# Expert stage of a vision-transformer block: order of register reads and weighing, and how the first matrices are placed

### What does this kernel compute?

```python
def _moe(tokens, router_w, w1, b1, w2, b2):
    logits = tokens.astype(jnp.float32) @ router_w.astype(jnp.float32).T
    probs = jax.nn.softmax(logits, axis=-1)
    rw, re = jax.lax.top_k(probs, TOP_K)                 # TOP_K = 2
    rw = rw / jnp.maximum(rw.sum(-1, keepdims=True), 1e-12)
    combine = jnp.zeros((N, E), tokens.dtype).at[jnp.arange(N)[:, None], re].set(rw)
    out = tokens
    for e in range(E):                                   # E = 8
        h = jax.nn.gelu(tokens @ w1[e] + b1[e], approximate=False)
        y = h @ w2[e] + b2[e]
        out = out + combine[:, e:e + 1] * y
    return out
```

### What does the change do?

The first matrices of the first 36 steps come into their buffer by two DMA transfers a step, issued by SyncE's queue, instead of by two ScalarE copies; the later 36 steps keep the copies. In the second product TensorE reads both expert numbers before it waits, and waits for the two halves of the preceding sum one by one. VectorE weighs the preceding step before it takes the low halves of Gelu, instead of after. Declarations are left out below.

```diff
@@ -411,6 +411,11 @@
                         experts.load(sp, 0, n)
                     sp.wait_ge(q_mm, 2 * NB)
                     experts.load_b2(sp)
+                if is_last(i, j, -1):
+                    sp.wait_ge(o_mm, 2 * NB)
+                    for n in range(2):
+                        experts.load_w1(sp, 0, n)
+
             schedule(sp, turn)
 
             def end(m, e, most):
@@ -1481,6 +1486,19 @@
             sp.dma_start(x_in[:, j, halves(h), :], records[bass.ds(first, HALF)].rearrange("(p c) n -> p c n", p=P))\
                 .then_inc(x_loaded[j], 16)
 
+    def load_w1(sp, i, j):
+
+        o = j % 2
+        if isinstance(i, int) and i == 0:
+            sp.wait_ge(w_lo_done, E)
+        wait(sp, h_mm, 2 * own(i, j, -2))
+        sp.sem_inc(apart, 1)
+        for h in range(2):
+            e = expert(sp, i, j, h)
+            sp.dma_start(w1_sb[:, o, h, :].bitcast(F32),
+                         every[:, 0, bass.ds(e, 1), :].rearrange("p a n -> p (a n)").bitcast(F32))\
+                .then_inc(w1_loaded[o], 16)
+
     def load_partial(sp, i, j):
 
 
@@ -1526,6 +1544,8 @@
             if isinstance(i, int) and i == TURNS // 2 - 1 and j == 0:
                 sp.wait_ge(table_ready, 5)
                 sp.wait_ge(pads_stored, 16 * (3 + 3 * LISTS))
+            if lives(i, j, 2) and not is_second(*at(i, j, 2), second):
+                load_w1(sp, *at(i, j, 2))
             if lives(i, j, STEPS):
                 load(sp, *at(i, j, STEPS), second)
             if isinstance(i, int) and i == 0 and j == STEPS - 1:
@@ -1541,10 +1561,13 @@
             sp.wait_ge(written[j], WRITES * TURNS)
 
     def tensor(pe):
-        def first(i, j):
+        def first(i, j, second):
 
             o = j % 2
-            pe.wait_ge(w1_here, 2 * own(i, j))
+            if is_second(i, j, second):
+                pe.wait_ge(w1_here, 2 * own(i, j, -NA))
+            else:
+                pe.wait_ge(w1_loaded[o], 16 * own(i, j) + 16 * (1 - o))
             pe.wait_ge(x_hi_done, 2 * own(i, j))
             pe.wait_ge(x_lo_done, 2 * own(i, j))
 
@@ -1564,11 +1587,12 @@
         def second(i, j):
 
             o = j % 2
+            of = [expert(pe, i, j, half) for half in range(2)]
             pe.wait_ge(g_lo_done, 2 * own(i, j))
-
-            wait(pe, y_full_done, 2 * own(i, j, -1))
             for half in range(2):
-                e = expert(pe, i, j, half)
+                e = of[half]
+                if lives(i, j, -1):
+                    pe.wait_ge(y_full_done, 2 * own(i, j, -1) - 1 + half)
                 for c in range(HC * half, HC * half + HC):
                     dst = pair[2][:, c // 2, (c % 2) * D:(c % 2) * D + D]
                     n = 0
@@ -1583,14 +1607,14 @@
 
         transposes(pe, 0, 1)
         pe.wait_ge(placed, NB + 1)
-        first(0, 0)
+        first(0, 0, False)
         pe.wait_ge(w_lo_done, 2 * E)
 
-        def turn(i, j, _):
+        def turn(i, j, latter):
             if lives(i, j, 2):
                 transposes(pe, *at(i, j, 2))
             if lives(i, j, 1):
-                first(*at(i, j, 1))
+                first(*at(i, j, 1), latter)
             second(i, j)
 
         schedule(pe, turn)
@@ -1598,7 +1622,7 @@
     def scalar(act):
         def take_w1(i, j):
 
-            wait(act, h_mm, 2 * own(i, j, -2))
+            act.wait_ge(h_mm, 2 * own(i, j, -2))
             act.sem_inc(apart, 1)
             for h in range(2):
                 e = expert(act, i, j, h)
@@ -1636,9 +1660,6 @@
 
         act.activation(warm[:, :], b1_sb[:, 0, 0:1], ACT.Gelu)
         high_x(act, 0, 1)
-        act.wait_ge(w_lo_done, E)
-        take_w1(0, 0)
-        take_w1(0, 1)
         gelu(0, 0)
         high_g(0, 0)
         act.wait_ge(w_lo_done, 2 * E)
@@ -1647,7 +1668,8 @@
         def turn(i, j, second):
             if lives(i, j, 2):
                 high_x(act, *at(i, j, 2))
-                take_w1(*at(i, j, 2))
+                if is_second(*at(i, j, 2), second):
+                    take_w1(*at(i, j, 2))
             if lives(i, j, 1):
                 gelu(*at(i, j, 1))
                 high_g(*at(i, j, 1))
@@ -1714,11 +1736,11 @@
                 add_b2(*at(i, j, -1))
             if lives(i, j, 2):
                 low_x(dve, *at(i, j, 2))
+            if lives(i, j, -1):
+                weigh(*at(i, j, -1), second)
             if lives(i, j, 1):
                 low_g(*at(i, j, 1))
                 take_share(*at(i, j, 1), second)
-            if lives(i, j, -1):
-                weigh(*at(i, j, -1), second)
             if isinstance(i, int) and i == 0 and j == 2:
                 second_places()
 
```

More of the change, by code:

```diff
@@ L77 @@
 Tokens = namedtuple("Tokens", "sync tensor scalar vector gpsimd")
-Experts = namedtuple("Experts", Tokens._fields + ("high_weights", "low_weights", "load", "load_b2", "transposes",
+Experts = namedtuple("Experts", Tokens._fields + ("high_weights", "low_weights", "load", "load_w1", "load_b2", "transposes",
                                                   "high_x", "low_x"))
@@ L1400, in phase2 @@
     x_loaded = [sem(f"records_in{n}") for n in range(STEPS)]
-    w1_here = sem("w1_here")
+    w1_loaded, w1_here = [sem(f"w1_in{n}") for n in range(2)], sem("w1_here")
     partial_loaded = [sem(f"partial_in{n}") for n in range(STEPS)]
@@ L1746, in gpsimd @@
         schedule(pool, turn)
-    return Experts(sync, tensor, scalar, vector, gpsimd, high_weights, low_weights, load, load_b2, transposes, high_x,
+    return Experts(sync, tensor, scalar, vector, gpsimd, high_weights, low_weights, load, load_w1, load_b2, transposes, high_x,
                    low_x)
```

### What did one profiled run look like?

One profiled execution on the slowest core, in us unless ns is written; L12 is line 12 of the kernel. 1 busy time (PEld: TensorE's weight loads), 2 busy tenths in 40 slices (PEclk: granted clock), 3 DMA queues, 4 the chain that ended last, 5 costly groups with the idle time before them and its releaser, 6 DMA issues. The chain is left out here.

```text
span 1475.4 us, 32790 instructions
## 1 busy us (share of the span) xinstructions
PE 1313.8 (89%) x8946; PEld 1200.4 (81%) x8947; DVE 1168.4 (79%) x3308; ACT 708.3 (48%) x1345; POOL 797.6 (54%) x811
## 2 busy tenths in 40 slices
PE   6899999999999999999999957888888888888884
PEld 5688888888888888888888857888888888888884
DVE  3689989998999999898989886666676776777774
ACT  1223232323232222313132467888899967767761
POOL 1246666666666575656666653444445445445445
PEclk9899999999999999999999978998999999999997
DMA  9402211121212121212121464344444566666652
GB/s 310 138 30 69 67 66 67 60 74 56 78 52 81 48 85 44 89 44 81 52 72 49 144 213 132 118 128 133 125 143 140 166 208 207 201 204 207 202 185 86
DMA packets 74088, 171.58 MB, mean 116 GB/s; under 512 B 14704, under 2 KB 24208, under 8 KB 73360
## 3 DMA queue, kind: packets, MB, share of 16 engines
q1 hardware_dynamic: 47856, 97.44, 22.9%
q0 software_dynamic: 26176, 73.47, 13.1%
HBM read 97.42 MB, written 84.90 MB: 124 GB/s over the span
## 5 line engine op out<-in xcount | busy, mean ns | idle before, releaser
L1346 POOL DMA_INDIRECT records<-rec,place_of x256 | 267.9, 1047 | 116.0 <-issue 68.5
L1579 PE MATMUL pair<-every,g_hi 128*128 x1152 | 239.8, 300 | 82.0 <-issue 64.4
L1579 PEld LDWEIGHTS pair<-every,g_hi 128*128 128x128 f32 x1152 | 196.0, 203 | 94.6 <-issue 94.5
L1742 POOL DMA_INDIRECT partial<-raw,row_of x144 | 138.9, 965 | 175.8 <-DVE raw L1702 141.1
L748 ACT ACTIVATE kt_sb<-pair,key_scale 128x256 f32<-128x256 f32 x128 | 50.2, 476 | 376.8 <-PE pair L527 376.8
L1559 PE MATMUL pair<-x_hi,w_sb 128*128 128x256 f32 x1152 | 226.3, 289 | 3.1 <-issue 3.1
L1742 POOL DMA_INDIRECT out<-raw,row_of x144 | 138.5, 962 | 138.9 <-DVE raw L1702 85.4
L1559 PEld LDWEIGHTS pair<-x_hi,w_sb 128*128 128x128 f32 x1152 | 186.0, 193 | 3.5 <-issue 3.5
L1677 DVE TENSOR_TENSOR g_lo<-pair,g_hi 128x512 fp32r<-128x512 f32 x144 | 92.7, 686 | 99.2 <-ACT g_hi L1625 95.9
L1579 PE MATMUL pair<-every,g_lo 128*128 x576 | 170.4, 296 | 0.0
L1686 DVE TENSOR_TENSOR y_full<-pair,b_sb 128x512 f32<-128x512 f32 x144 | 99.6, 692 | 82.8 <-DVE raw L1702 47.7
(11 more groups left out here) (202 smaller groups left out, 3317.3 us busy)
## 6 DMA issues: line engine op xcount, KB each, us to landing
x_in<-records SPq DMA_DIRECT2D x144, 272.0 KB
raw<-partial SPq DMA_DIRECT2D x72, 256.0 KB, 3.6
x_sb<-x_fm SPq DMA_DIRECT2D x32, 512.0 KB, 3.6
records<-rec,place_of POOLq DMA_INDIRECT x258, 2.4
raw<-w SPq DMA_DIRECT2D x16, 256.0 KB, 5.8
records<-pads SPq DMA_DIRECT2D x2, 1904.0 KB, 13.3
records<-pads SPq DMA_DIRECT2D x14, 272.0 KB, 4.0
partial<-raw,row_of POOLq DMA_INDIRECT x144
```

Source lines behind the costliest of these rows:

```text
L1346: pool.indirect_dma_start(records, bass.IndirectOffsetOnAxis(ap=place_of[:, j, n, c:c + 1], axis=0), rec[:, j, c, :], None).then_inc(scatt ...
L1579: mm = pe.matmul(dst, x[:, o, k, c * P:(c + 1) * P], w, start=(n == 0), stop=(n == 3 * KC - 1))
L1742: pool.indirect_dma_start(dst, bass.IndirectOffsetOnAxis(ap=row_of[:, j, c:c + 1], axis=0), y_sb[:, j, c, :], None).then_inc(written[j], 16)
```

### How long did it take before?

| | |
|---|---|
| time, median of 3 runs | 1484.03 us (1469.71 to 1514.81) |
| profiled execution: its own time, span | 1477.26 us, 1475.4 us |
| mean granted TensorE clock | 0.971 of full speed |
| busy, share of the span: TensorE, VectorE, ScalarE, GpSimd | 89%, 79%, 48%, 54% |
| moved by DMA | 171.58 MB, mean 116 GB/s |

### What happened to the run time?

Change in run time: -4.9%.

The kernel with the change takes 1402.08 us (median of four runs, 1399.6 to 1404.0) beside 1479.86 us for the kernel before: a ratio of 0.951, 95% interval 0.945 to 0.957. The profiled execution took 1399.59 us, its span is 1397.6 us.

What follows compares the result with a forecast made beforehand. ScalarE's load was taken to bound the first half, and TensorE's late register reads to cause second-half idling. Savings of 40 and 30 us, together 70 off 1484, were given as 1412 us, 8 times in 10 between 1382 and 1450.

Steps and rivals of the forecast that it cites:

- In the first half ScalarE comes first: First half of the steps: ScalarE, busy 266 of 300 us or 7.5 us a step, was said to set the pace.
- 40 us from moving its copies to the DMA queues: First half: moving 2.1 us of copies a step off ScalarE was to save 1.1 us in each of 36 steps.
- The transfer's latency is hidden: First-half transfers of first matrices: a buffer free more than a whole step before use was to hide their latency.
- the 7.3 expected: First half with copies moved to the DMA queues: a step was forecast at about 7.3 us.
- the 7.0 that were counted: DMA queues in a first-half step: 3.8 us already used plus some 3.2 us of new transfer, together 7.0 us.
- 3.2 were counted: New first-half transfer of 1 MB a step: some 3.2 us of queue time, from 319 GB/s at a share of 0.96.
- 30 us in the second half from reading ahead and weighing earlier: Second half: of 38 us TensorE idled before its second product, 30 were counted as won.
- Register reads as the path, weighing as help: Second half: expert-number reads after the waits were put on TensorE's path; earlier weighing would let VectorE's next sums start sooner.
- Slower by contention of transfers and scatters: First half: transfers and scatters slowing each other to 10 us a step would give about 1508 us; slower given 0.04.

### Why the prediction came out right in its time and wrong in a cause

The main cause: the kernel before was held in both halves of the expert stage by one loop. VectorE took Gelu's low part, then weighed the preceding step, then made the next sums; TensorE waited for both sums, read the expert numbers and only then began its second product. That chain was longer than TensorE's own work and left it idle for some 2 us in every two steps, and the two reorderings cut it. With them and without the transfers the kernel took 1394.1 us, 79.6 us less than before (ratio 0.947), while the transfers alone gained nothing: four executions took 1495.5 to 1525.8 us, beside 1473.75 us before. In the whole change the transfers cost a few us: it took 1402.1 us, 8.0 more than without them, by the medians of two sets of runs, and 3.6 more by the two traced executions, which show 13 us lost in the first six steps of the stage, and won back some 5 in the rest of the first half and between 4 and 5 elsewhere.

- **"In the first half ScalarE comes first", and 40 us from moving its copies to the DMA queues.** This is the step that failed. A busy 266 of 300 us was taken for the bound. But the second half, with ScalarE busy for 198 us, had steps hardly shorter: that comparison stood in the same windows. With the copies moved and nothing else, a first-half step still took 8.6 us in the traced execution; with the copies kept and the loop cut, it fell from 8.24 to 7.15 us. Only there does ScalarE bind (busy for 195 of 195 us), and moving the copies wins the last 0.2 us (6.96). Of the 36 us that the first half gained from its seventh step on, 31 come with the reorderings alone.
- **The transfer's latency is hidden.** In settled steps, from the seventh on, yes: no wait for the matrices shows there, and the 7.0 us a step are near the 7.3 expected. But it is TensorE that sets them (busy for 190.8 of 195 us): at a DMA share of 0.88 the queues were used for 6.1 us of a step, not the 7.0 that were counted, and 2.6 us more than without the transfers (0.49 of 7.15 us), where 3.2 were counted. At the start no: the first transfers stood behind stores of pads, with the DMA engines at a share of 0.9 and more, and one first product waited 15.3 us. The first six steps took 73.1 us with the transfers and 60.2 us without.
- **30 us in the second half from reading ahead and weighing earlier.** Right in kind, too small: its steps gained 42 us, and the stage's end some 7 more. Of 38 us of idle time 36 went, not 30, and TensorE's busy time fell as well, from 6.9 to 6.6 us a step (249.9 us for 2032 matmuls, 245.0 us for 2070, 56 to a step, the clock at 1.00 in both). Each gap had cost some 0.25 us more than it showed as idle: 0.16 us of a wait are covered by the counted time of the matmul before it, and the matmul behind it takes 0.09 us longer to hand on.
- **Register reads as the path, weighing as help.** Half right. Reading ahead alone took 0.77 us off the chain (from the end of the sums to the next second product it was 0.26 instead of 1.03 us), but only 0.35 us off a step: in a loop where a longer gap in one step makes the next one shorter, a cut is shared between the two. Nor was weighing only help: without the early weighing the whole change lost 26 of its 78 us, without TensorE's part 18 us.
- **Slower by contention of transfers and scatters** (a first-half step of 10 us). Contention did not bring that; steps stayed at 7.0 us.

So that the sum came near 78 us with 70 is in part luck: 40 us were credited to the transfers, which cost time, and the 30 us of the reorderings were too few. (1484 less 70 is 1414, not the 1412 that was forecast; it changes nothing here.) The Trainium skill's "Perfetto Trace Analysis", section "Optimization Strategy", says that the same gap repeating on the engine that should be busy can mean too few buffers for the next tile. Here the repeating gap did stand before the one PSUM buffer of the second product; it went from 38.1 to 1.8 us with no buffer added, by releasing that buffer earlier. Whether a second buffer would have done the same was not run.

### What carries over to other kernels?

An engine that is busy for nine tenths need not be the bound, and a stretch in which it is less busy but which runs at nearly the same pace is the sign of that: follow one gap around the loop, from the bound engine's work through the others back to its next wait, and compare that length with the engine's own work. Here gaps that alternated long and short were the mark of such a loop over two steps, and a cut of 0.77 us came off each step by about half. Before moving work off an engine that is near its limit, price what the new route adds where it starts, behind what else stands in that queue.

### What did the hardware show unexpectedly?

In the kernel before, eight gaps of 2.2 to 2.5 us stood before every second step from 927 to 1048 us. Behind seven of them TensorE's clock was granted at half (0.50, 1.2 GHz) for all or most of the next 3 us; behind the eighth, 2.16 us long and after the same kind of steps, it stayed at 1.00, and the uneven pairs (a long gap in one step, none in the next) ended. Gaps of 0.5 to 1.5 us in every step left it at 1.00 (1155 to 1440 us). The same loop thus cost 17.2 us for two uneven steps and 15.7 us for two even ones, and it could stay in either. A scatter in time goes with that: with the transfers alone the mean granted clock of the four executions was 0.964, 0.948, 0.941 and 0.940 at 1495.5, 1514.6, 1521.6 and 1525.8 us, and the trace of the longest has the uneven pairs up to the end, with less work on ScalarE. The kernels with either reordering, whose traces show the full clock in the settled steps, varied by less than 0.4%.
